# A recurrent scan with one wait less, the drive's chunks in pieces, and the clip of p behind the last base

### Which function is being tuned?

```python
def _derivative(q, p, drive, coupling, bias):
    i_couple = jnp.tanh(q) @ coupling.T
    dq = q - q ** 3 / 3.0 - p + drive + i_couple + bias
    dp = EPSILON * (q + ALPHA - BETA * p)
    return (dq, dp)
...
# one step: four derivatives, then
q_next = q + DT / 6.0 * (dq1 + 2 * dq2 + 2 * dq3 + dq4)
p_next = p + DT / 6.0 * (dp1 + 2 * dp2 + 2 * dp3 + dp4)
q_next = jnp.clip(q_next, -CLAMP, CLAMP)
p_next = jnp.clip(p_next, -CLAMP, CLAMP)
```

### Which lines change?

The wait of the first prefix scan on `cube_less_ready` is dropped (the scan also waits for a square that ScalarE makes later, in order). A chunk of the drive is made in two parts over columns (steps 2 and 3 of 16), its f16 high part in two halves (steps 4 and 5) and its low part in two halves (steps 5 and 6), all in the second stage. The clip of p goes from behind the polynomial to behind the guess and the base; the wait on `p_next_ready` goes. `p_kept`, `p_sum1`, `p_sum3` and `q_lo` move to later places.

```diff
             def spread_p(now):
                 act.wait_ge(p_ready, now)
                 nc.scalar.activation(p_hi[:, now % 2, :], p1[:, :], ACT.Copy, scale=1.0 / SHORT_UNIT).then_inc(p_hi_ready, 1)
-                nc.scalar.activation(p_kept[:, :], p1[:, :], ACT.Copy, scale=NEXT_P)
...
                                      scale=by_cube_short).then_inc(guess_square_ready, 1)
+                nc.scalar.activation(p_kept[:, :], p1[:, :], ACT.Copy, scale=NEXT_P)
                 act.wait_ge(clip_ready, now)
...
-                nc.scalar.activation(addend[:, :, 2], cube_hi[:, :], ACT.Copy, scale=-1.0).then_inc(cube_less_ready, 1)
+                nc.scalar.activation(addend[:, :, 2], cube_hi[:, :], ACT.Copy, scale=-1.0)
...
                 squared(1, q_act)
+                if chunk and now % FIRST in (2, 3):
+                    act.wait_ge(xf_in, 16)
+                    driven(chunk, now % FIRST - 2)
+                elif chunk and now % FIRST in (4, 5):
+                    driven_high(chunk, now % FIRST - 4)
                 act.wait_ge(r2_ready, now)
                 short(1, r2_q[:, :])
-                if chunk:
-                    act.wait_ge(xf_in, 16)
-                    driven(chunk, 0)
...
                 short(2, r3_q[:, :])
-                if chunk:
-                    driven(chunk, 1)
...
                 squared(3, state[2])
-                if chunk:
-                    driven_high(chunk)
...
-                dve.wait_ge(clip_ready, now)
-                axpy(p_sum1[:, :], q1, NEXT_Q[0], p_kept[:, :]).then_inc(booked[0], 1)
                 dve.wait_ge(square_ready[0], now)
                 cubic(0, q1, LINEAR[0])
-                dve.wait_ge(q_16_ready[0], now)
-                axpy(q_lo[:, :], q1, 1.0 / SHORT_UNIT, q_16[:, 0, :], ALU.subtract).then_inc(q_lo_ready, 1)
+                axpy(p_sum1[:, :], q1, NEXT_Q[0], p_kept[:, :])
                 dve.wait_ge(poly_ready[0], now)
                 dve.wait_ge(coupled[0], now)
                 nc.vector.tensor_tensor(q_act, state[0], poly[:, 0, :], ALU.subtract).then_inc(act_ready[1], 1)
                 nc.vector.tensor_tensor(q2, state[0], poly[:, 0, :], ALU.subtract).then_inc(q2_ready, 1)
+
+                dve.wait_ge(q_16_ready[0], now)
+                axpy(q_lo[:, :], q1, 1.0 / SHORT_UNIT, q_16[:, 0, :], ALU.subtract).then_inc(q_lo_ready, 1)
...
-                dve.wait_ge(cube_less_ready, now)
                 cube_low(1, factor1[:, :, :].rearrange("p n k -> p (n k)"), now)
...
-                dve.wait_ge(booked[0], now)
-                axpy(p_sum2[:, :], q2, NEXT_Q[1], p_sum1[:, :]).then_inc(booked[1], 1)
+                axpy(p_sum2[:, :], q2, NEXT_Q[1], p_sum1[:, :]).then_inc(booked[0], 1)
+                if chunk and now % FIRST in (5, 6):
+                    drive_low(chunk, now % FIRST - 5)
...
-                axpy(p_next[:, :], state[2], 2.0 * NEXT_Q[3], p_sum3[:, :]).then_inc(p_next_ready, 1)
+                axpy(p_next[:, :], state[2], 2.0 * NEXT_Q[3], p_sum3[:, :])
                 cubic(1, state[2], LINEAR[3])
-                dve.wait_ge(p_next_ready, now)
                 if now < T:
-                    clipped(p1[:, :], p_next[:, :], P_LOW, p_high).then_inc(p_ready, 1)
-                if chunk:
-                    drive_low(chunk)
+                    axpy(guess23[:, :], state[2], 4.0, back[:, :]).then_inc(guess23_ready, 1)
                 dve.wait_ge(poly_ready[1], now)
                 axpy(base3[:, :], q_sum2[:, :], 1.0 / 3.0, poly[:, 1, :], ALU.subtract).then_inc(base3_ready, 1)
                 if now < T:
-                    axpy(guess23[:, :], state[2], 4.0, back[:, :]).then_inc(guess23_ready, 1)
+                    clipped(p1[:, :], p_next[:, :], P_LOW, p_high).then_inc(p_ready, 1)
                 dve.wait_ge(base3_ready, now)
                 dve.wait_ge(coupled[3], now)
```

More of the change, by code:

```diff
@@ L281, in fhn_attention_ffn @@
         cube_hi_ready = sem("cube_hi_ready")
-        cube_less_ready = sem("cube_less_ready")
         cube_lo_ready = [sem(f"cube_lo_ready{s}") for s in range(2)]
@@ L286, in fhn_attention_ffn @@
         r3_ready = sem("r3_ready")
-        booked = [sem(f"booked{s}") for s in range(3)]
-        p_next_ready = sem("p_next_ready")
+        booked = [sem(f"booked{s}") for s in (1, 2)]
         p_ready = sem("p_ready")
@@ L455, in driven, with driven_high @@
                                      bias=bias_h[:, c:c + 1], scale=by_half).then_inc(drive_done, 1)
-            def driven_high(k):
+            def driven_high(k, i):
                 act.wait_ge(drive_done, 2 * k + 2)
-                steps = slice(k * FIRST, (k + 1) * FIRST)
+                steps = slice(k * FIRST + i * FIRST // 2, k * FIRST + (i + 1) * FIRST // 2)
                 nc.scalar.activation(d_hi[:, steps, :], drive[:, steps, :], ACT.Copy,
@@ L483, in _ @@
             driven(0, 1)
-            driven_high(0)
+            driven_high(0, 0)
+            driven_high(0, 1)
             spread_p(1)
@@ L487, in _ @@
                 q1 = trace[:, now - 2, :] if now > 1 else q0[:, :]
-                chunk = now // FIRST + 1 if now % FIRST == 2 and now // FIRST + 1 < DRIVE_CHUNKS else 0
+                chunk = now // FIRST + 1 if now // FIRST + 1 < DRIVE_CHUNKS else 0
                 piece = now - 1 - (T - SPLIT_STEPS)
@@ L712, in low_p, with drive_low @@
                      ALU.subtract).then_inc(p_lo_ready, 1)
-            def drive_low(k):
-                dve.wait_ge(d_hi_done, k + 1)
-                steps = slice(k * FIRST, (k + 1) * FIRST)
+            def drive_low(k, i):
+                dve.wait_ge(d_hi_done, 2 * k + i + 1)
+                steps = slice(k * FIRST + i * FIRST // 2, k * FIRST + (i + 1) * FIRST // 2)
                 axpy(d_lo[:, steps, :], drive[:, steps, :], 1.0 / SHORT_UNIT, d_hi[:, steps, :],
@@ L728, in _ @@
             nc.vector.memset(addend[:, :, 1], -HALF_H / SHORT_UNIT).then_inc(factors_set, 1)
-            drive_low(0)
+            drive_low(0, 0)
+            drive_low(0, 1)
             for now in range(1, T + 1):
@@ L767, in _ @@
                 nc.vector.tensor_tensor(q_sum1[:, :], q2, q1, ALU.subtract)
-                dve.wait_ge(booked[0], now)
-                axpy(p_sum2[:, :], q2, NEXT_Q[1], p_sum1[:, :]).then_inc(booked[1], 1)
+                axpy(p_sum2[:, :], q2, NEXT_Q[1], p_sum1[:, :]).then_inc(booked[0], 1)
+                if chunk and now % FIRST in (5, 6):
+                    drive_low(chunk, now % FIRST - 5)
                 low_tanh(2, hi23, now)
                 cube_low(2, factor2.rearrange("p n k -> p (n k)"), now)
-                dve.wait_ge(booked[1], now)
+                dve.wait_ge(booked[0], now)
                 axpy(r3_q[:, :], r2_q[:, :], -BACK, state[1]).then_inc(r3_ready, 1)
                 axpy(q_sum2[:, :], state[1], 2.0, q_sum1[:, :])
-                axpy(p_sum3[:, :], state[1], NEXT_Q[2], p_sum2[:, :]).then_inc(booked[2], 1)
                 if now < T:
                     nc.vector.tensor_tensor(back[:, :], x_step[:, :], q2, ALU.subtract)
+                axpy(p_sum3[:, :], state[1], NEXT_Q[2], p_sum2[:, :]).then_inc(booked[1], 1)
                 if piece > 0:
@@ L786, in _ @@
                 dve.wait_ge(square_ready[3], now)
-                dve.wait_ge(booked[2], now)
-                axpy(p_next[:, :], state[2], 2.0 * NEXT_Q[3], p_sum3[:, :]).then_inc(p_next_ready, 1)
+                dve.wait_ge(booked[1], now)
+                axpy(p_next[:, :], state[2], 2.0 * NEXT_Q[3], p_sum3[:, :])
                 cubic(1, state[2], LINEAR[3])
-                dve.wait_ge(p_next_ready, now)
                 if now < T:
-                    clipped(p1[:, :], p_next[:, :], P_LOW, p_high).then_inc(p_ready, 1)
-                if chunk:
-                    drive_low(chunk)
+                    axpy(guess23[:, :], state[2], 4.0, back[:, :]).then_inc(guess23_ready, 1)
                 dve.wait_ge(poly_ready[1], now)
@@ L1032, in _ @@
                 if (now - 1) % FIRST == 0:
-                    pe.wait_ge(d_ready, (now - 1) // FIRST + 1)
+                    pe.wait_ge(d_ready, 2 * ((now - 1) // FIRST) + 2)
                 pe.wait_ge(p_lo_ready, now)
```

### What did one profiled run look like?

One profiled execution on the slowest core, in us unless ns is written; L12 is line 12 of the kernel. 1 busy time (PEld: TensorE's weight loads), 2 busy tenths in 40 slices (PEclk: granted clock), 3 DMA queues, 4 the chain that ended last, 5 costly groups with the idle time before them and its releaser, 6 DMA issues.

```text
span 629.3 us, 28509 instructions
## 1 busy us (share of the span) xinstructions
PE 528.5 (84%) x10583; PEld 433.9 (69%) x10583; DVE 531.7 (84%) x4174; ACT 384.9 (61%) x2421; POOL 10.7 (2%) x33
## 2 busy tenths in 40 slices
PE   3788888888888888888887888888888888998997
PEld 2666666666666666666666666666666675887897
DVE  5888888888999898989998898999999986756576
ACT  3666666666666666666666666666666664346463
POOL 3000000000000000000000000000000002000000
PEclk9999999999999999999999999999999999989999
DMA  4000000000000111100000000000000000000002
GB/s 158 20 19 21 20 20 20 20 20 19 21 19 21 36 36 38 36 4 3 4 3 3 4 3 4 3 5 3 3 4 3 4 3 0 1 1 2 2 1 68
DMA packets 6507, 10.57 MB, mean 17 GB/s; under 512 B 1744, under 2 KB 3040, under 8 KB 6368
## 3 DMA queue, kind: packets, MB, share of 16 engines
q1 hardware_dynamic: 6368, 8.76, 4.6%
HBM read 7.70 MB, written 1.05 MB: 14 GB/s over the span
## 4 chain that ended last, share of the span: by engine, by line
DVE 60%; ACT 18%; PE 15%; issue 6%; DMA 0%; ACTq 0%; DVEq 0%
DVE cubes L705 9%; ACT q L471 9%; DVE th_lo L697 7%; ACT psum L464 6%; DVE poly L700 4%; DVE p L722 4%; DVE trace L722 4%; DVE guess L692 4%; DVE psum L756 4%; DVE psum L692 4%; DVE p_next L692 4%; DVE r_q L692 3%; DVE base L692 2%; ACT square L467 2%; DVE factor L757 2%
## 5 line engine op out<-in xcount | busy, mean ns | idle before, releaser
L1001 PE MATMUL psum<-hi,c_lo 128*128 128x8 f16 x2048 | 157.6, 171 | 16.0 <-DVE c_lo L685 2.6
L1001 PE MATMUL psum<-th_lo,c_hi 128*128 128x8 f16 x2048 | 139.0, 175 | 22.0 <-DVE th_lo L697 4.8
L1001 PE MATMUL psum<-hi,c_hi 128*128 128x8 f16 x2048 | 155.0, 169 | 0.0
L1005 PE MATMUL psum<-resid,diag 128*128 128x16 f16 x1024 | 107.0, 180 | 48.7 <-DVE p_lo L692 48.7
L1001 PEld LDWEIGHTS psum<-hi,c_lo 128*128 128x128 f16 x2048 | 124.5, 106 | 26.8 <-ACT hi L502 24.2
L1001 PEld LDWEIGHTS psum<-th_lo,c_hi 128*128 128x128 f16 x2048 | 94.9, 108 | 69.4 <-DVE th_lo L697 29.3
L697 DVE TENSOR_TENSOR th_lo<-psum,hi 128x16 f16<-128x16 f32 x512 | 88.5, 173 | 45.5 <-ACT psum L464 41.6
L1001 PEld LDWEIGHTS psum<-hi,c_hi 128*128 128x128 f16 x2048 | 121.5, 104 | 0.0
L471 ACT ACTIVATE q<-r_q 128x16 f16<-128x16 f32 x256 | 55.3, 216 | 97.4 <-DVE r_q L692 97.4
L1005 PE MATMUL psum<-p_hi,diag 128*128 128x16 f16 x896 | 111.4, 178 | 0.0
L1005 PEld LDWEIGHTS psum<-resid,diag 128*128 128x128 f16 x1024 | 66.9, 105 | 59.3 <-DVE p_lo L692 54.3
(11 more groups left out here) (200 smaller groups left out, 1356.8 us busy)
## 6 DMA issues: line engine op xcount, KB each, us to landing
w_ffn<-in_w_gate_up_t SPq DMA_DIRECT2D x8, 256.0 KB, 2.8
w_ffn<-in_w_down_t SPq DMA_DIRECT2D x4, 256.0 KB, 2.9
xt<-in_x_tok SPq DMA_DIRECT2D x4, 256.0 KB, 3.1
hm<-in_cond_row SPq DMA_DIRECT2D x4, 256.0 KB, 3.4
out_y<-xt SPq DMA_DIRECT2D x8, 128.0 KB, 1.8
qtok<-in_x_feat SPq DMA_DIRECT2D x1, 896.0 KB, 5.2
ct<-in_coupling_t SPq DMA_DIRECT2D x1, 256.0 KB, 2.7
wqt<-in_wq_t SPq DMA_DIRECT2D x1, 256.0 KB, 5.2
```

The source lines that it names most:

```text
L1001: return mm(state[s][:, m * B:(m + 1) * B], part[:, k, m * P:(m + 1) * P], moving[:, k * B:(k + 1) * B], start=start, stop=stop)
L1005: return mm(state[s], diag[:, which, :], moving, start=False, stop=stop)
```

### How fast was the old version?

| what | value |
|---|---|
| median of 3 runs | 629.94 us (627.7 to 630.01) |
| profiled execution, its own time | 631.14 us |
| its span in the profile | 629.3 us |
| VectorE busy | 531.7 us (84% of the span) |
| TensorE matmul busy | 528.5 us (84%) |
| ScalarE busy | 384.9 us (61%) |
| chain that ended last, by engine | VectorE 60%, ScalarE 18%, TensorE 15%, issue 6% |
| clip of q (`trace`), 128 times | first start 14.3 us, last start 516.4 us |
| granted TensorE clock, mean | 0.992 |

### What was predicted before the run?

The prediction took the scan's 128 serial steps of about 3.9 us, with VectorE named most, as the bound; 13 us lost against 13 gained, with a small lean to faster, gave 628.5 us, range 621 to 636.

### What happened to the run time?

New time over old: 1.0053, so slower.

The changed kernel takes 632.42 us (median of 10 runs, 630.9 to 635.47) where the kernel before took 629.88 us (10 runs, 627.7 to 630.11). The ratio is 1.0053, 95% interval 1.0036 to 1.0070: slower by half a per cent.

The account below looks back on a forecast made before the run.

Parts of the forecast that it names:

- The large terms: In the scan: 13 us lost by the late clip of p against 13 us gained by dropped wait and chunk pieces.
- the lean that was to decide the direction: At p_lo on VectorE: some steps already start it late and lose less; small lean to faster, chance 0.33 beyond 0.5%.
- The late clip loses 0.10 us per step, 13 us in all: End of a step: p_lo not before 303.49, clip of q not before 303.57 instead of 303.47; 127 steps, 13 us lost.
- The clip of q waits because it is issued behind p_lo: VectorE, in order: clip of q follows p_lo and releases square, polynomial and next state; about 0.10 us lost per step.
- The dropped wait of the first prefix scan is worth 0.06 us per step, 8 us: First prefix scan: starts 0.10 us after its square, a handover took 0.04; if the wait causes it, 8 us return.
- The chunks in pieces give back 5.3 us: Drive-chunk steps take 4.67 us against 3.91; pieces of 0.4 us or less fit idle time, seven chunks return 5.3 us.

### Why the prediction missed

The main cause of the measured outcome is the place of p's clip: with only the order of three VectorE instructions put back as it had been (the clip of p, then the base, from which the next state is made, then the guess for the next step), the changed kernel took 618.73 us and not 632.42. In the kernel before, the late clip alone, with the guess ahead of the base, cost 14.3 us (644.95 beside 630.66). These 13.7 to 14.3 us eat up all that the rest of the change brings (ratio 0.9835 to the kernel before, 618.73 beside 629.17 us in the same comparison: 10.4 us).

The prediction weighed 13 us of loss against 13 us of gain, leaned to faster and said 628.5 us; measured were 632.42 us beside 629.88. The large terms were right and nearly cancel, as forecast; the lean that was to decide the direction was wrong. Point by point:

- *The late clip loses 0.10 us per step, 13 us in all.* Right in mechanism, slightly small. Counted from the subtraction that opens a step's last stage, the clip of q came at 1.07 and not 0.95 us, 0.12 us later: `p_lo` stands ahead of it and waits for `p_hi`, which is made from the clipped p. Taken back in the changed kernel it was worth 13.7 us, put alone into the kernel before 14.3 us. With p's clip put back but the guess left ahead of the base, the step fell only from 3.94 to 3.90 us, because the base, and with it the next state, then came 0.07 us later than in the kernel before; with the base ahead of the guess again too it was 3.82.
- *The clip of q waits because it is issued behind p_lo.* That is half of it. With `p_lo` moved behind the clip of q, that clip came 0.17 us earlier, but the step shortened by only 0.05 us: TensorE waited for `p_lo` all the same.
- *The dropped wait of the first prefix scan is worth 0.06 us per step, 8 us.* Right: 0.07 us in the trace, and the wait alone put back into the changed kernel made the step 0.07 us longer (3.94 to 4.01), 9 us.
- *The chunks in pieces give back 5.3 us.* Right by the trace: 5.1 us; no step stands out for its chunk any more. No run changed this part alone.
- *A small lean to faster, because in some steps VectorE starts p_lo late anyway and loses less.* This is the step that failed. In the kernel before, `p_lo` began 0.13 to 0.39 us behind the end of `p_hi` in 11 steps. Seven of them are the steps that made a whole chunk, and with the chunks in pieces they become steps like the others; the other four stood behind pauses of VectorE that nothing in the profile explains. In the changed kernel `p_lo` begins within 0.04 us of that end in 121 of 127 steps, so there is next to nothing left to lose less by. The pauses came to cost more instead: steps held up by them lost 5.0 us in all and not 2.5, because from step 36 to step 111 the pauses return to the same places of a step, at two of which each costs 0.35 us. With a `memset` more on VectorE in each step the places wandered, and such steps lost 3.4 us; with the scan's wait put back, 2.6. With these 2.5 us, and a balance of 0.9 against the change in the step times (0.05 x 120 - 5.1), the scan is 3.3 us longer, and the kernel ends on the other side of the one before.

### What carries over to other kernels?

Follow what an instruction releases before it is put later. The clip of p was no longer in the way of the base, but it starts a chain (clip, `p_hi` on ScalarE, `p_lo` on VectorE, products on TensorE) that had next to no slack left: `p_lo` began 0.05 us after `p_hi` had ended (303.30 to 303.35), and where it waits for nothing else it begins 0.04 us after (304.82 to 304.86 in the changed kernel). A change with several parts can hide a loss of 14 us under gains of the same size, so time the parts one by one. Here the change with the old order of clip, base and guess took 1.65% less time than the kernel before (618.73 beside 629.17 us). A wait that another one implies can still cost when it stands on the chain: here 0.07 us a step.

### What did the runs show that was not expected?

- VectorE pauses at regular intervals with nothing in the profile to release it, and a pause makes a step up to 0.36 us longer. In the changed kernel the pauses that can be seen come about 15.1 us apart (241.39, 256.53, 271.65 us). Four such intervals make 15 steps, and that pattern repeats: two pauses cost 0.35 us each, one, ahead of `p_lo`, costs 0.05 us, since the wait for `p_hi` covers the rest, and where the fourth is due, nothing shows. In the kernel before they came some 14.3 us apart (351.06 and 379.65 us are two intervals) and at many places, in part in idle time.
- The intervals go by VectorE's instructions and not by the steps. In the changed kernel a step has 31 records and, by count in its source, 3 waits that stand alone, 34 in all; a few steps have a piece of the drive besides. From the held-up write at 241.88 us to the one at 421.52, 45 steps later, these are 1401 records and 135 waits: 1536, which is 12 times 128. So 15 steps make almost exactly four intervals, and the pauses return to their places. One instruction more in each step made the places wander. The scan's wait counts as one too: held-up steps lost 5.0 to 6.0 us in the four kernels of this case without it and with nothing in its stead, and 2.4 to 3.4 us in the four that have it or the additional `memset`. So dropping that wait, which gained 9 us, also brought some 2.4 us of longer pauses (5.0 against 2.6 us with the wait put back).
- What the pauses are was not shown. One sign points to the fetching of instructions. The pages of the profile count the packets of a DMA queue of that kind, first of the changed kernel, then of the one before (packets, MB, share of 16 DMA engines' time):

```profile
q14 instruction: 55, 0.45, 0.2%
q14 instruction: 56, 0.46, 0.3%
```

The four kernels with 34 instructions to a step have 55 packets, the four with 35 have 56: one packet of some 8 KB more for 128 VectorE instructions more. When the packets land is not in the profile. The Trainium skill, in "Runtime: NRT & Kernel Launch", section "Instruction fetch mechanics", has each engine refill its instructions in blocks of 256, with the crossing of a boundary mostly hidden. If these are refills, the trace disagrees in both: the interval is half of that, and a crossing in a busy place costs 0.35 us.
